# Routing, dense attention's start and the ternary feed-forward of a two-layer decoder, reordered on one core

**Trace summary.** One profiled execution on the slowest core, in us unless ns is written; L12 is line 12 of the kernel. 1 busy time (PEld: TensorE's weight loads), 2 busy tenths in 40 slices (PEclk: granted clock), 3 DMA queues, 4 the chain that ended last, 5 costly groups with the idle time before them and its releaser, 6 DMA issues.

```text
span 3810.0 us, 48962 instructions
## 1 busy us (share of the span) xinstructions
PE 3205.8 (84%) x18520; PEld 2173.0 (57%) x18615; DVE 2075.2 (54%) x3515; ACT 1548.1 (41%) x2649; POOL 1436.8 (38%) x1337
## 2 busy tenths in 40 slices
PE   7899975888896759999994699988999999367877
PEld 3343432333333438888883588877788887245554
DVE  3445443887784534444444445555544444667777
ACT  2222221776773114444441344433444444444443
POOL 2333322322312456666654434354434333012323
PEclk9899996999998779999996899999999999689888
DMA  3000000000001016666663201120100100300000
GB/s 107 1 1 1 1 1 9 4 1 1 1 1 65 23 62 194 193 197 197 197 191 102 59 23 45 33 79 28 39 23 28 40 23 7 143 1 12 9 12 14
DMA packets 134093, 206.50 MB, mean 54 GB/s; under 512 B 10810, under 2 KB 64911, under 8 KB 132708
## 3 DMA queue, kind: packets, MB, share of 16 engines
q1 hardware_dynamic: 116452, 152.98, 12.2%
q0 software_dynamic: 17408, 50.38, 4.6%
HBM read 161.29 MB, written 42.04 MB: 53 GB/s over the span
## 4 chain that ended last, share of the span: by engine, by line
PE 49%; DVE 18%; issue 8%; ACT 7%; POOL 3%; DMA 2%; POOLq 1%; SPq 0%; ACTq 0%; DVEq 0%; another core or an unknown queue 0%
PE ps L1352 9%; PE ps L1354 8%; PE ps L1353 8%; PE ps L825 2%; PE ps L814 2%; PE ps L803 2%; DVE d_PTl L1861 2%; DVE d_mx L1846 2%; PE ps L2136 2%; PE ps L1139 2%; ACT d_PTh L1761 1%; PE ps L2156 1%; ACT d_qk L1746 1%; DVE d_qk L1838 1%; PE ps L779 1%
## 5 line engine op out<-in xcount | busy, mean ns | idle before, releaser
L1951 POOL TENSOR_SCALAR d_P<-d_P,d_rv 128x128 f32<-128x128 f32 (+3 forms) x256 | 276.6, 1092 | 549.9 <-DVE d_rv L1854 549.8
L980 DVE TENSOR_REDUCE b_mx<-ps 128x2 f32<-128x1024 f32 x256 | 309.4, 1223 | 82.2 <-PE ps L803 75.2
L902 ACT ACTIVATE b_PT<-ps 128x512 f32<-128x512 f32 x512 | 291.5, 597 | 79.5 <-PE ps L814 54.9
L1474 POOL TENSOR_TENSOR x_wl<-x_wr,x_wh 128x1024 fp32r<-128x1024 f32 x96 | 227.6, 2402 | 185.2 <-ACT x_wh L1398 185.2
L1754 ACT ACTIVATE d_P<-ps,d_nb 128x128 f32<-128x128 f32 (+3 forms) x256 | 135.0, 527 | 258.8 <-DVE d_nb L1848 250.1
L1352 PE MATMUL ps<-d_xh,d_wh 128*128 128x512 f32 x512 | 214.6, 419 | 1.6 <-DVE d_xl L1823 1.6
L1861 DVE TENSOR_TENSOR d_PTl<-ps,d_PTh 128x384 fp32r<-128x384 f32 (+1 forms) x192 | 114.7, 598 | 165.7 <-ACT d_PTh L1761 165.7
L1353 PE MATMUL ps<-d_xl,d_wh 128*128 128x512 f32 x512 | 203.7, 398 | 0.0
L1354 PE MATMUL ps<-d_xh,d_wl 128*128 128x512 f32 x512 | 202.8, 396 | 0.0
L1352 PE MATMUL ps<-x_XH,x_wh 128*128 128x512 f32 x512 | 199.7, 390 | 1.4 <-DVE x_XL L1438 1.4
L1354 PE MATMUL ps<-x_XH,x_wl 128*128 128x512 f32 x512 | 199.8, 390 | 0.0
(11 more groups left out here) (351 smaller groups left out, 8699.5 us busy)
## 6 DMA issues: line engine op xcount, KB each, us to landing
x_wr<-in_L_ffn_w SPq DMA_DIRECT2D x32, 1024.0 KB
eoscr<-x_eo SPq DMA_DIRECT2D x32, 1024.0 KB, 5.5
x_wr<-in_L_ffn_w SPq DMA_DIRECT2D x32, 512.0 KB
d_w<-in_L_attn_W_Q SPq DMA_DIRECT2D x32, 256.0 KB
d_w<-in_L_attn_W_K SPq DMA_DIRECT2D x32, 256.0 KB
d_w<-in_L_attn_W_V SPq DMA_DIRECT2D x32, 256.0 KB
d_wo<-in_L_attn_W_O SPq DMA_DIRECT2D x16, 512.0 KB, 3.7
X<-in_x SPq DMA_DIRECT2D x4, 1024.0 KB, 13.6
```

Source lines behind the costliest of these rows:

```text
L902: e.activation(M.PT[:, half, y, h, :], ps[:, 4 + y, :], ACT.Exp, scale=0.25).then_inc(S["b_ex"], 1)
L980: e.tensor_reduce(M.mx[:, r % 2, c0:c0 + 2], ps[:, 2 * (t % 2):2 * (t % 2) + 2, :], AX.X, ALU.max).then_inc(S["b_mx"], 1)
L1474: e.tensor_tensor(M.wl[:, z, k:k + 2, :], W.wr[:, z, k:k + 2, :], M.wh[:, z, k:k + 2, :].bitcast(F32), ALU.subtract).then_inc(S["x_wl"], 1)
L1951: e.tensor_scalar(P, P, M.rv[:, y, q:q + 1], None, ALU.mult).then_inc(S["d_nm"], 1)
```

**Timings so far.**

| What | us |
|---|---|
| timed runs | 3817.40, 3818.82, 3825.83 (median 3818.82) |
| profiled execution, its own time | 3811.4 |
| span of the profiled execution | 3810.0 |
| TensorE busy | 3205.8 (84%) |
| VectorE busy | 2075.2 (54%) |
| ScalarE busy | 1548.1 (41%) |
| GpSimd busy | 1436.8 (38%) |

**Computes.**

```python
x = x + latent_attention(layernorm(x), ...)              # 16 heads of 32, causal
x = x + grouped_attention(layernorm(x), ctx, ctx)        # 32 query heads, 8 kv heads, no mask
x = x + ffn(layernorm(x))                                # below
x = x + dense_attention(layernorm(x), ...)               # 16 heads of 128, causal, biases
x = x + 0.6 * sigmoid(si + sj) + 0.4 * layernorm(x)      # si, sj: ctx times a vector each
x = x + ternary_ffn(layernorm(x))                       # below

def ffn(r):                                              # first layer
    h = rmsnorm(r, norm_w, 1e-6)
    top-4 of softmax(h @ gate_w.T) over 32 experts, weights renormalised;
    an expert takes at most 512 rows: silu(h@g)*(h@u) @ w2, weighted by its token's choice
    return r + routed + silu(h @ shared_gate) * (h @ shared_up) @ shared_down

def ternary_ffn(x):                                      # second layer, 512 -> 2048 -> 512
    q(v): per token, scale = 128 / max|v|, clip(round(v*scale), -128, 127) / scale
    t(w): scale = 1 / mean|w|, clip(round(w*scale), -1, 1) / scale
    i = silu(q(x) @ t(w_gate).T) * (q(x) @ t(w_up).T)
    return q(hadamard_2048(i)) @ t(w_down).T
```

**Modification.** Functions of three stages are rewritten; latent and cross attention and the experts are untouched.

**Routing.** Norm and gate weights are loaded first, expert weights last. All four batches keep their transposed tokens (`hT`). The second norm's root comes from the first norm's variance, on VectorE, with no squares. ScalarE takes all transposes out of PSUM and adds the residual, as one activation with scale and bias. Statistics stand one batch ahead, and the next batch's tokens are normalised and scaled right behind a batch's choice. `shared_order` deals the shared expert's products out. GpSimd's powers stand between scatters. The lookup of the combine slots (`pick(b, 1, ...)`) is done for all batches at the end.

**Dense start.** The loads of tiles 0 to 3 go out with no wait, two tiles into buffers not yet in use; powers are taken per tile, the weight splits stand behind all four.

**Tail.** Tokens are quantised two steps ahead, and rounding is dealt out anew: ScalarE adds MAGIC while scaling, VectorE clips and takes it off. The butterflies: each engine does sums and differences for its own 64 columns of 128, all three levels in a row, no wait between the engines until the end. They stand ahead of the step's first gating on VectorE; before, the three levels stood at substeps 0, 1 and 2, with one gating between the second and third. Weights are quantised by 512 columns of all four row blocks. The mix's banks and the order ahead of the loop change.

```diff
 routing
+def shared_order(n):
+    up, down = lambda b, f: ("up", b, f), lambda b: [("down", b, t) for t in range(4)]
+    return ([], [up(0, 0), up(0, 1)], down(0) + [up(1, 0)], [up(1, 1)] + down(1),
+            [up(2, 0), up(2, 1)] + down(2) + [up(3, 0), up(3, 1)] + down(3))[n]
 route_sp
-    expert_load(e, a, W, G, 0)
-    expert_load(e, a, W, G, 1)
+    e.dma_start(M.nw[:, :], ...).then_inc(S["c_nw"], 16)
+    e.dma_start(M.gw[:, :, :], ...).then_inc(S["c_gw"], 16)
     ...
+    expert_load(e, a, W, G, 0)
+    expert_load(e, a, W, G, 1)
 route_pe (per batch: transposes, logits, then)
+        for part in shared_order(b):
+            shared(part)          # "up": waits c_X >= 4(b-1)+2f+2; "down": waits c_ag >= 2b+2
         e.wait_ge(S["c_ms"], b + 1)
         ...                       # mask sums
+    for part in shared_order(B):
+        shared(part)
 route_act
+            e.activation(G.X[:, i, :], G.X[:, i, :], ACT.Identity, bias=M.ab[:, i, 1:2], scale=M.ab[:, i, 0:1]).then_inc(S["c_xa"], 1)
 route_dve
+    for b in range(B):
+        if b + 1 < B:
+            stats(b + 1)
+        choose(b)
+        if b + 1 < B:
+            norms(b + 1)
+            scaled(b + 1)
+        parts = shared_order(b)
+        for part in parts[0:2]:
+            shared(part)
+        place(b)
+        for part in parts[2:]:
+            shared(part)
 route_pool
+        scatter(b, 0)             # four indirect DMAs
+        if b + 2 < B:
+            rstd(b + 2)
+        scatter(b, 1)
+        if b + 2 < B:
+            inverse(b + 2)
+        scatter(b, 2)
+        scatter(b, 3)
 dense_pool
-    fetch(0)
-    fetch(1)
-    for j in range(3):
-        split_w(0, j)
-    for t in range(2, 4):
+    for t in range(4):
         fetch(t)
+        if t >= 2:
+            ln_rstd_pool(e, S, G, range(t - 2, t - 1), t - 1)
+    split_w(0, 0)
+    ln_rstd_pool(e, S, G, range(2, 3), 3)
+    split_w(0, 1)
+    ln_rstd_pool(e, S, G, range(3, 4), 4)
+    split_w(0, 2)
 tail_dve, levels (tail_pool: the same over DCOL:128, after a wait for f_qi)
+DCOL = 64
+    def levels(i):
+        ...
+        for f in range(3):
+            ci, co = (halves(v[:, z, :, 0:DCOL], 1 << f) for v in ((M.ya, M.yb) if f % 2 == 0 else (M.yb, M.ya)))
+            if f:
+                e.wait_ge(dv.sem, t)
+            e.tensor_tensor(co[:, :, 0, :, :], ci[:, :, 0, :, :], ci[:, :, 1, :, :], ALU.add)
+            u = e.tensor_tensor(co[:, :, 1, :, :], ci[:, :, 0, :, :], ci[:, :, 1, :, :], ALU.subtract)
 tail_act
+        e.activation(M.tx[:, :], M.xn[:, :], ACT.Copy, bias=MAGIC, scale=M.am[:, i, 2:3]).then_inc(S["f_tx"], 1)
+        e.activation(yv, yv, ACT.Copy, bias=MAGIC, scale=M.sc[:, i, 2:3]).then_inc(S["f_yv"], 1)
 tail_dve
+        e.tensor_scalar(M.qx[:, i % 2, :], M.tx[:, :], MAGIC + 127.0, MAGIC, ALU.min, ALU.subtract).then_inc(S["f_qx"], 1)
+        e.tensor_scalar(M.qi[:, i % 2, :], flat(M.yb[:, i % 2, :, :]), MAGIC + 127.0, MAGIC, ALU.min, ALU.subtract).then_inc(S["f_qi"], 1)
 tail_dve, ahead of the loop
+    mix(0), mix(1), scale(0), quant(0, 0..3), mix(2), stats(0..2), small(0), whole(0), small(1), whole(1),
+    scale(1), scales(0), quant(1, 0), quant(1, 1), mix(3), quant(1, 2), quant(1, 3)
 tail_dve, step n: k=0 levels(n-2); k=1,3,5,7 gate(n, k//2); k=1 scales(n+1), small(n+2); k=3 peak(n-2), down(n-3);
                   k=4 whole(n+2); k=6 shrink(n-2); k=7 stats(n+3)
```

More of the change, by code:

```diff
@@ L1113, in route_pe, with shared @@
     ps = G.ps
+    def shared(part):
+        kind, b, t_i = part
+        if kind == "up":
+            f = t_i
+            if b == 0 and f == 0:
+                e.wait_ge(S["c_wts"], 48)
+            if b:
+                e.wait_ge(S["c_X"], 4 * (b - 1) + 2 * f + 2)
+            for w, r in ((M.wg, 3 + 2 * f), (M.wu, 4 + 2 * f)):
+                for k in range(4):
+                    t = e.matmul(ps[:, r, :], w[:, k, f * 128:f * 128 + 128], M.hT[:, b, k, :], start=k == 0, stop=k == 3)
+                t.then_inc(S["c_gu"], 1)
+        else:
+            e.wait_ge(S["c_ag"], 2 * b + 2)
+            for k in range(2):
+                t = e.matmul(ps[:, 3 + t_i, :], M.ag[:, k, t_i * 128:t_i * 128 + 128], M.wd[:, k, :], start=k == 0, stop=k == 1)
+            t.then_inc(S["c_dn"], 1)
     for b in range(B):
@@ L1158, in route_act, with shared, turn @@
     ps = G.ps
-    def front(b):
-        z = b % 2
+    def shared(part):
+        kind, b, f = part
+        if kind == "up":
+            e.wait_ge(S["c_gu"], 4 * b + 2 * f + 1)
+            if b:
+                e.wait_ge(S["c_ag"], 2 * (b - 1) + f + 1)
+            e.activation(M.sg[:, f, :], ps[:, 3 + 2 * f, :], ACT.Silu).then_inc(S["c_sg"], 1)
+    def turn(b):
+        for t_i in range(4):
+            e.wait_ge(S["c_hTp"], 4 * b + t_i + 1)
+            e.activation(M.hT[:, b, :, t_i * 128:t_i * 128 + 128], four(ps[:, t_i % 2, :]), ACT.Copy).then_inc(S["c_hT"], 1)
@@ L1164, in front @@
             e.wait_ge(S["c_y"], i + 1)
[L1165 to L1187, removed]
@@ L1190, in route_dve @@
-def route_dve(e, S, M, W, G):
-    ps, dv = G.ps, Own(S["dve"])
-    eo = G.cst[:, C_EOFF:C_EOFF + 32].unsqueeze(1).broadcast_to([128, 4, 32])
[L1194 to L1208, removed]
@@ L2269, in tail_act @@
     mix(2)
+    for h in range(4):
+        settle(0, h)
     absum(1, 0)
     absum(1, 1)
-    for h in range(4):
-        settle(0, h)
-    mix(3)
+    small(0)
+    small(1)
     absum(1, 2)
     absum(1, 3)
-    for h in range(4):
-        settle(1, h)
-    small(0)
     spare(("in", 0))
+    settle(1, 0)
+    settle(1, 1)
+    mix(3)
+    settle(1, 2)
+    settle(1, 3)
     for n in range(NT + 3):
@@ L2401, in tail_dve @@
     e.tensor_scalar(M.si[:, :], ps[:, 0, 0:16], M.bb[:, 0:1], None, ALU.add).then_inc(S["e_si"], 1)
-    for b in range(3):
-        mix(b)
+    mix(0)
+    mix(1)
     scale(0)
@@ L2406, in tail_dve @@
         quant(0, h)
+    mix(2)
+    for i in range(3):
+        stats(i)
+    small(0)
+    whole(0)
+    small(1)
+    whole(1)
+    scale(1)
+    scales(0)
+    quant(1, 0)
+    quant(1, 1)
     mix(3)
[L2408 to L2411 removed]
+    quant(1, 2)
+    quant(1, 3)
     for n in range(NT + 3):
         for k in range(8):
[L2414 to L2420 removed]
+            if k == 0:
+                if n == 1:
+                    scale(2)
+                if 0 <= n - 2 < NT:
+                    levels(n - 2)
             if n < NT and k % 2 == 1:
                 gate(n, k // 2)
[L2423 to L2428 removed]
+            if k == 1:
+                if n + 1 < NT:
+                    scales(n + 1)
+                if n + 2 < NT:
+                    small(n + 2)
+            if k == 3:
+                if 0 <= n - 2 < NT:
+                    peak(n - 2)
+                if 0 <= n - 3 < NT:
+                    down(n - 3)
+            if k == 4 and n + 2 < NT:
+                whole(n + 2)
+            if k == 6 and 0 <= n - 2 < NT:
+                shrink(n - 2)
+            if k == 7 and n + 3 < NT:
+                stats(n + 3)
             if n == 1 and k % 2 == 1:
```

403 lines of the change are left out of this document (213 added, 190 removed).

**Predicted.** TensorE was taken as the routing's new bound, with butterfly turn-taking eating the last stage's gain. Routing -50, dense start -13, last stage +1 sum to -62: profiled execution 3749, median 3757 us, range 3712 to 3790.

**Effect.** Change in run time: -2.6%.

The changed kernel takes 3720.03 us in the median of four runs (3716.52 to 3730.41), the kernel before 3818.11 beside it: a ratio of 0.9744, 95% interval 0.972 to 0.9768, or 98.1 us less.

What follows compares the result with a forecast made beforehand.

Steps and rivals of the forecast that it cites:

- the sums behind placing 3.9 us late: Routing, after batch 3: a sum behind placing frees the next product's bank 3.9 us on; TensorE's work ends at 1347.3.
- The rival in which the routing doesn't fill: Routing: sums into X wait behind whole fronts, TensorE idles in each batch, half of 50 us goes: 3782 us; chance 0.16.
- The collision of a split with the last combination: Dense start: VectorE's combination of tile 3 waits out GpSimd's row of weight splits, charged 4.1 us; projection 13.3 us earlier.
- a second one: Dense start: another collision with GpSimd's weight splits would leave a gain of 8 us; without any collision 17.
- Ahead of the tail's loop: Before the last stage's loop: first gating from 3344.7 to 3355.2, 4 us back in steps 0 and 1: +6.4 us.
- I let it keep its turn through both: Last stage's butterflies: GpSimd keeps its turn through two instructions per level; 10.9 us to the gating, a step 26.5 us.
- the prediction's own sign, steps below 25: Last stage: the prediction called itself wrong if steps fell below 25 or rose above 28 us.
- the first rival, turns after every instruction: Last stage's butterflies: engines alternate after each instruction, 9.5 us to the gating, step 25.1 or 23.5; 3730 us; chance 0.17.
- the one dense row: Dense start, kernel before: one VectorE instruction of 7.51 us ended 0.5 us after GpSimd's third weight split.
- the routing's four instructions: Routing, kernel before: four normalisations took 3.81 us beside GpSimd's residual sums, one let through after each.
- Side by side: Last stage's butterflies: the engines run beside each other, TensorE's 20.9 us per step is the bound: 3673 us; chance 0.06.
- GpSimd's runs of 64 columns: Last stage's butterflies: three loops per instruction might double GpSimd's 1.22 us, 7.3 us more per step: 3859 us; chance 0.06.

Runs made afterwards that it cites:

- dve_all: The kernel after, with all 128 columns of the butterflies on VectorE and none on GpSimd: 3671.81 us, ratio 0.9601.

**Why the prediction was right or wrong.**

**Routing: right.** 53.5 us against 50, and the steps: TensorE starts on the first scaled tokens 7.5 us after the stage's start (forecast 8.4); a wait for sums of 3.6 in batch 2 (forecast about 5); none for the table, whose last scatters ended at 1330.8, before TensorE's last product at 1354.5. Not foreseen was the wait of 7.7 in batch 3: I had the sums behind placing 3.9 us late, but not placing itself behind a late signal. The rival in which the routing doesn't fill is out. Of the routing's edits only the spreading of the shared work was run alone; what each of the others is worth is not shown.

**Dense start: right in sum.** 12.3 against 13.3. The collision of a split with the last combination came, but cost 2.6 us (5.72 against 3.11) and not the 4.1 charged; a second one, with the last but one normalisation, took 2.2 (2.71 against 0.54). With a second one I had forecast a gain of 8, not 12. That the sum came out within 1 us is in part luck: one collision was charged too high, the other not at all. No run undoes this stage's edits alone.

**Ahead of the tail's loop: right.** The first gating is 97.6 us after the stage's start, before 87.1: 10.5 later, to the tenth as forecast. The first butterflies are 6.8 later (forecast 6.4).

**The step of the tail: wrong in one term.** The failed step is "I let it keep its turn through both: 0.6, then three times 2.45 ... 10.9 us to the gating". It was 9.1. Everything behind it follows: an idle time of 2.4 us, not 4.1, and steps of 24.4 and 22.7 where 26.5 stood: nine times 2.1 and four times 3.8 are 34 us, of the 35 by which the tail came out better. (Smaller terms nearly cancel: the first of the thirteen steps had taken 24.9 before, not 27.3, and step 15 and the end came out 3 us better than forecast.) By the prediction's own sign, steps below 25, this part was wrong. It is the first rival, turns after every instruction, which I gave 0.17 and priced at 9.5 us and 25.1 or 23.5 for the step: the trace shows both kinds of step, each 0.7 to 0.8 us shorter, with 24.4 more often than 22.7. The time lies inside the stated range because the range reached down to this rival's, not because the forecast's step held. The Trainium skill's rule, "SBUF — State Buffer", "Who interferes with whom", that the winner has the port pair for the whole instruction, fits these rows (1.80 us). It doesn't tell why at the dense start one VectorE instruction was shut out through six of GpSimd's (7.92 us). I had set the one dense row above the routing's four instructions, which were nearer in kind: short instructions on both engines, both starting together.

That the mechanism, exclusion, was right is shown by the rows and by `dve_all`. The 9.1 us to the gating are the sum of both engines' work taken in turns, an estimate from the rows above: 6 x 0.55 + 5 x 1.16 = 9.1. And when one partner leaves, VectorE does twice its share alone in 7.06.

**The other rivals.** Side by side is out (1.80 us for 0.55 of work). GpSimd's runs of 64 columns cost nothing that shows: about 1.16 us of its own for 512 elements, less than the 1.22 priced.

**What no part held.** The +11.7 us of the first two stages in the trace after. I compared one profiled execution with one; a term of 10 us that belongs to no edit is the difference between two executions, and the granted clock goes with it.

**What to carry to other kernels.**

Where two engines shut each other out, as VectorE and GpSimd do in these rows, giving the second a share of a chain that somebody waits for can make the chain longer (9.08 us against 7.06 here): count the sum of both, not the larger. Ask first which single instruction the bounding engine waits for, and put that one in front; moving one gating ahead of two butterfly levels gave as much (48 us) as taking all of GpSimd's work away. And when stages end in barriers, compare them stage by stage: the noise of an untouched one can be as large as a step of the forecast.

**What the runs showed of the hardware that was not expected.**

- Behind nine of thirteen idle times of 2.4 us (steps 3 to 15) TensorE ran at the half clock for a while (granted 0.58 over 3.7 us), which cost 1.6 us; behind the other four it didn't, and behind 0.38 us (`dve_all`) it never did.
- TensorE's signals reached VectorE up to 13.6 us after the product when a row of sixteen indirect scatters ran on GpSimd, three of them within 0.2 us of each other, 2.8 us after the row's last instruction; in the kernel after it was 4.0 us (mask sums at 1301.9, VectorE at 1305.84, the row's end at 1303.6). A pause in the row cut it to 2.3 us, and with half the scatters it was gone. In the three runs with a late signal it came 1.6 to 2.8 us after the row's end. What holds the signals is not shown.
- Whether VectorE waits for one GpSimd instruction or for a whole row depends on something that none of the edits tried (form, length, output type) touched (above).
